# Normalising the late features on ScalarE, and a reordered entry into the first attention

### What is the reference?

```python
x = L0_attn_a_x                                   # (4, 1024, 256), float32
x = x + attn_a(layernorm(x), kernel, WO)          # 16 heads of 64
x = x + ffn(layernorm(x), w1, b1, w2, b2)         # 256 -> 1024 -> gelu -> 256
x = x + attn_b(layernorm(x), ...)                 # low-rank q, k, v, rotary positions
x = x + ffn(layernorm(x), w1, b1, w2, b2)

def attn_a(x, kernel, WO):
    q, k, v = (einsum("bsm,hmd->bhsd", x, kernel[i]) for i in range(3))
    scores = einsum("bhsd,bhtd->bhst", q, k) / (d * d * h)
    out = einsum("bhst,bhtd->bhsd", softmax(scores), v)
    return out.transpose(0, 2, 3, 1).reshape(b, s, d * h) @ WO[0]
```

### What was edited?

VectorE's normalisation of the late blocks goes to ScalarE as four activations with scale and bias; the statistics are taken one step earlier, and the two transposes of a block are spread over two steps. At the start of the features ScalarE normalises the second block. In the entry of the first attention, projected units alternate between two banks, ScalarE converts units 1 and 2 a place earlier in its order, the first values' projections and their copies come later, the row of ones in k2 is filled in the midst of the entry, and the late blocks of x are loaded in pairs over three windows of the entry. GpSimd splits wk before it clears q2 and splits wv.

```diff
     def load(self, sp, c):
+        sp.wait_ge(self.s_x[c % 2], 16 * (c // 2))
         sp.dma_start(self.x[:, c * BT:(c + 1) * BT, :],
-                     self.tiles[:, c * BT:(c + 1) * BT, :]).then_inc(self.s_x[min(c, 2)], 16)
+                     self.tiles[:, c * BT:(c + 1) * BT, :]).then_inc(self.s_x[c % 2], 16)
...
     def power(self, pool, c):
+        if c > 1:
+            pool.wait_ge(self.s_h, BT * (c - 1))
...
+    def apply_on_act(self, act, c, h):
+
+        norm = self.norms[c % 2]
+        act.wait_ge(norm.s_shift, c + 1)
+        for j in range(BT):
+            act.activation(h[:, j * E:(j + 1) * E], tile_of(self.x, c * BT + j), ACT.Identity,
+                           bias=norm.shift[:, j:j + 1], scale=norm.rstd[:, j:j + 1]).then_inc(self.s_h, 1)
...
             for c in range(2):
                 fa.stats(dve, c)
-            for c in range(2):
-                fa.apply(dve, c, h[:, c, :])
+            fa.shifts(dve, 0)
+            fa.apply(dve, 0, h[:, 0, :])
+            fa.shifts(dve, 1)
             for c in range(2):
                 for k in range(EC):
                     fa.low(dve, c, k, part(c, k, 0), part(c, k, 1), ps[:, c, k, :])
 
         @block.scalar
         def _(act):
+            act.wait_ge(fa.s_h, BT)
+            fa.apply_on_act(act, 1, h[:, 1, :])
...
+            places = {(2, 1): 0, (2, 3): 1, (3, 1): 2, (3, 2): 3} if rope is None else {(0, 3): 0, (1, 1): 1, (1, 3): 2, (2, 1): 3}
+            return places.get((u, b)) if first else None
 
         def first_v_kept(t, u, b):
 
             first = isinstance(t, int) and t == -1
-            return {(1, 1): 0, (1, 3): 1, (2, 1): 2, (2, 3): 3}.get((u, b)) if first else None
+            places = {(2, 3): 0, (3, 1): 1, (3, 2): 2, (3, 3): 3} if rope is None else {(1, 1): 0, (1, 3): 1, (2, 1): 2, (2, 3): 3}
+            return places.get((u, b)) if first else None
 
         def late_block(t, u, b, behind):
 
-            c = 4 * u + b + 2 - behind
-            return c if late is not None and isinstance(t, int) and t == 0 and 2 <= c < BLOCKS else None
+            if late is None or not isinstance(t, int):
+                return None
+            c = 16 * t + 4 * u + b + 3 - behind
+            return c if 2 <= c < BLOCKS else None
+
+        def in_entry(t, n):
+
+            return rope is None and isinstance(t, int) and 1 <= 8 * t + n <= 6
+
+        def unit_bank(t, n):
+
+            return ps_o[:] if in_entry(t, n) and n % 2 == 1 else ps_t[:, 0, :]
+
+        def entering(t):
+
+            return isinstance(t, int) and t == -1
+
+        def turned_at(t, u, b):
+
+            n = converted(u, b)
...
+            return {8: (8, 9), 9: (10,), 10: ()}.get(n, (n,)) if entering(t) and rope is None else (n,)
...
+            if isinstance(t, int) and 4 * t + w == 0 and b == 0:
+                pe.wait_ge(s_nat_l, 6)
...
-            pe.wait_ge(s_nat_l, due(t, 8, n))
+            pe.wait_ge(s_nat_l, due(t, 8, n - 1 if in_entry(t, n) else n))
...
-                mm = pe.matmul(ps_t[:, 0, :], w[:, wb * P:(wb + 1) * P], feat[:, fb + f, cols],
+                mm = pe.matmul(unit_bank(t, n), w[:, wb * P:(wb + 1) * P], feat[:, fb + f, cols],
...
-                n = late_block(t, u, b, 1)
+                n = late_block(t, u, b, 2)
                 if n is not None:
-                    late_transpose(pe, n, 0)
+                    late_transpose(pe, n, 1)
                 if live(t, 4, u, NGROUP):
                     scores(pe, t, u, b)
                 if live(t, 32, c + 1, 8 * NGROUP):
                     maxima(pe, t, c + 1)
+                n = late_block(t, u, b, 1)
                 if n is not None:
-                    late_transpose(pe, n, 1)
+                    late_transpose(pe, n, 0)
...
-                n = late_block(t, u, b, 2)
-                if n is not None:
-                    late.store(act, n, 1, late_parts[1])
-                n = late_block(t, u, b, 1)
-                if n is not None:
-                    late_high(act, n, 0)
+                turned, made = late_block(t, u, b, 2), late_block(t, u, b, 1)
+                if turned is not None:
+                    late.store(act, turned, 0, late_parts[0])
+                    late_high(act, turned, 1)
+                if made is not None:
+                    late.apply_on_act(act, made, late_h)
...
-                if n is not None:
-                    late.store(act, n, 0, late_parts[0])
-                    late_high(act, n, 1)
+                if made is not None:
+                    late_high(act, made, 0)
+                if turned is not None:
+                    late.store(act, turned, 1, late_parts[1])
...
-                    convert_hi(act, t, n)
+                    for m in turned_at(t, u, b):
+                        convert_hi(act, t, m)
...
+                if rope is None and entering(t) and (u, b) == (2, 1):
+                    flat = k2[:].rearrange("p a b c -> p (a b c)")
+                    act.wait_ge(s_const, 2)
+                    act.activation(flat[0:1, :], ones[0:1, 0:1].to_broadcast([1, 4 * S]), ACT.Copy).then_inc(s_init, 1)
...
-                made, turned = late_block(t, u, b, 0), late_block(t, u, b, 1)
+                measured, made, turned = (late_block(t, u, b, i) for i in range(3))
                 if turned is not None:
-                    late.low(dve, turned, 0, *late_parts[0], ps_t[:, 1, :])
-                if made is not None:
-                    late.stats(dve, made)
+                    late.low(dve, turned, 1, *late_parts[1], ps_t[:, 1, :])
+                if measured is not None:
+                    late.stats(dve, measured)
...
                     reduce(dve, t, c + 1)
-                if turned is not None:
-                    late.low(dve, turned, 1, *late_parts[1], ps_t[:, 1, :])
-                if made is not None:
-                    late.apply(dve, made, late_h)
+                if measured is not None:
+                    late.shifts(dve, measured)
                 if converting:
                     convert_lo(dve, t, n)
+                if made is not None:
+                    late.low(dve, made, 0, *late_parts[0], ps_t[:, 1, :])
...
+                if entering(t):
+                    sp.wait_ge(s_init, 2)
...
+            if late is not None and entering(t) and u > 0:
+                late_loads(sp, u)
+
+        def late_loads(sp, u):
+            for c in (2 * u, 2 * u + 1):
+                late.load(sp, c)
...
-            if late is not None:
-                for c in range(2, BLOCKS):
-                    late.load(sp, c)
-            sp.wait_ge(s_init, 2)
             run(sp, sp_window)
 
         @block.gpsimd
         def _(pool):
             pool.memset(ones[:], 1.0).then_inc(s_const, 1)
+            split(pool, 0, wq_r, wq_h[:, 0, :], wq_l[:, 0, :], s_wqr, s_unit, 0, s_wq, 0, 2)
+            split(pool, 0, wk_r, wk_h[:], wk_l[:], s_wkr, s_unit, 0, s_wk, 0, 2)
             pool.memset(q2[0:D, :, :, :].bitcast(F32), 0.0).then_inc(s_init, 1)
-            split(pool, 0, wq_r, wq_h[:, 0, :], wq_l[:, 0, :], s_wqr, s_unit, 0, s_wq, 0, 2)
             split(pool, -1, wv_r, wv_h[:], wv_l[:], s_wvr, s_vp, due(-1, 4, 4), s_wv, 1, 1)
...
-            act.wait_ge(s_const, 2)
-            act.activation(flat[0:1, :], ones[0:1, 0:1].to_broadcast([1, 4 * S]), ACT.Copy).then_inc(s_init, 1)
+            if rope is not None:
+                act.wait_ge(s_const, 2)
+                act.activation(flat[0:1, :], ones[0:1, 0:1].to_broadcast([1, 4 * S]), ACT.Copy).then_inc(s_init, 1)
```

More of the change, by code:

```diff
@@ L159, in __init__ @@
         self.tiles = x_in.rearrange("(n p) e -> p n e", p=P)
-        self.s_x = [sem("s_x0"), sem("s_x1"), sem("s_x_rest")]
+        self.s_x = [sem("s_x0"), sem("s_x1")]
         self.s_h, self.s_t, self.s_hi, self.s_lo = sem("s_h"), sem("s_t"), sem("s_hi"), sem("s_lo")
@@ L164, in load, with shifts @@
     def load(self, sp, c):
+        sp.wait_ge(self.s_x[c % 2], 16 * (c // 2))
         sp.dma_start(self.x[:, c * BT:(c + 1) * BT, :],
-                     self.tiles[:, c * BT:(c + 1) * BT, :]).then_inc(self.s_x[min(c, 2)], 16)
+                     self.tiles[:, c * BT:(c + 1) * BT, :]).then_inc(self.s_x[c % 2], 16)
     def stats(self, dve, c):
-        dve.wait_ge(self.s_x[min(c, 2)], 16 if c < 2 else 16 * (BLOCKS - 2))
+        dve.wait_ge(self.s_x[c % 2], 16 * (c // 2 + 1))
         self.norms[c % 2].stats(dve, 0, c, lambda j: tile_of(self.x, c * BT + j))
     def power(self, pool, c):
+        if c > 1:
+            pool.wait_ge(self.s_h, BT * (c - 1))
         self.norms[c % 2].power(pool, 0, c)
+    def shifts(self, dve, c):
+        self.norms[c % 2].shifts(dve, 0, c)
     def apply(self, dve, c, h):
-        self.norms[c % 2].shifts(dve, 0, c)
-        if c > 2:
-            dve.wait_ge(self.s_t, EC * c)
         for j in range(BT):
             self.norms[c % 2].apply(dve, j, h[:, j * E:(j + 1) * E], tile_of(self.x, c * BT + j)).then_inc(self.s_h, 1)
```

(44 more changed lines are left out.)

### What does the profiler show before the change?

One profiled execution on the slowest core, in us unless ns is written; L12 is line 12 of the kernel. 1 busy time (PEld: TensorE's weight loads), 2 busy tenths in 40 slices (PEclk: granted clock), 3 DMA queues, 4 the chain that ended last, 5 costly groups with the idle time before them and its releaser, 6 DMA issues. The chain is left out here.

```text
span 3788.7 us, 61346 instructions
## 1 busy us (share of the span) xinstructions
PE 3604.4 (95%) x17248; PEld 2338.4 (62%) x17248; DVE 2263.4 (60%) x2976; ACT 1677.7 (44%) x3216; POOL 2623.4 (69%) x1467
## 2 busy tenths in 40 slices
PE   6899999999999999997986999999999999999799
PEld 4566666666666666656873555656565656665488
DVE  5644444544444444445756777777777777777354
ACT  3344444444444444443543444444444444444354
POOL 3678777877777787773323777888787878887521
PEclk8899999999999999998997999999999999999899
DMA  5343443344334433411115444444444444444100
GB/s 144 107 90 76 103 89 84 78 104 89 79 78 111 87 78 82 89 40 33 45 56 107 82 83 104 86 86 86 105 86 85 86 105 86 86 86 83 37 18 28
DMA packets 422788, 309.55 MB, mean 82 GB/s; under 512 B 259088, under 2 KB 296848, under 8 KB 421776
## 3 DMA queue, kind: packets, MB, share of 16 engines
q1 hardware_dynamic: 415472, 284.68, 34.7%
q10 hardware_dynamic: 7200, 23.60, 2.0%
HBM read 86.26 MB, written 19.40 MB: 28 GB/s over the span
## 5 line engine op out<-in xcount | busy, mean ns | idle before, releaser
L997 POOL TENSOR_TENSOR a_rs<-a_rs,a_p 128x1024 f32<-128x1024 f32 x384 | 917.2, 2389 | 341.6 <-ACT a_p L888 324.2
L997 POOL TENSOR_TENSOR b_rs<-b_rs,b_p 128x1024 f32<-128x1024 f32 x384 | 916.1, 2386 | 272.5 <-ACT b_p L888 255.1
L911 DVE TENSOR_REDUCE a_nmax<-a_ps_x 128x1 fp32r<-128x1024 f32 x508 | 621.9, 1224 | 768.6 <-PE a_ps_x L662 765.0
L911 DVE TENSOR_REDUCE b_nmax<-b_ps_x 128x1 fp32r<-128x1024 f32 x508 | 622.0, 1224 | 364.9 <-PE b_ps_x L662 357.4
L888 ACT ACTIVATE a_p<-a_ps_s 128x512 f32<-128x512 f32 x1024 | 530.9, 607 | 411.4 <-PE a_ps_s L678 411.1
L888 ACT ACTIVATE b_p<-b_ps_s 128x512 f32<-128x512 f32 x1024 | 529.8, 607 | 358.9 <-PE b_ps_s L678 349.4
L694 PE MATMUL b_ps_o<-b_p,b_v 128*64 128x512 f32 x2048 | 467.7, 598 | 0.0
L694 PE MATMUL a_ps_o<-a_p,a_v 128*64 128x512 f32 x2048 | 467.7, 598 | 0.0
L677 PE MATMUL a_ps_s<-a_q,a_k 128*128 128x512 f32 x1024 | 419.8, 410 | 1.2 <-DMA a_q<-a_nmax 1.0
L677 PE MATMUL b_ps_s<-b_q,b_k 128*128 128x512 f32 x1024 | 417.3, 408 | 3.5 <-DMA b_q<-b_nmax 3.0
L678 PE MATMUL a_ps_s<-a_q,a_k 128*128 128x512 f32 x1024 | 407.7, 398 | 0.0
(11 more groups left out here) (177 smaller groups left out, 5509.1 us busy)
## 6 DMA issues: line engine op xcount, KB each, us to landing
a_q<-a_nat_h SPq DMA_DIRECT2D x250, 128.0 KB, 2.3
a_k<-a_nat_h SPq DMA_DIRECT2D x250, 128.0 KB, 2.4
b_q<-b_nat_h SPq DMA_DIRECT2D x250, 128.0 KB, 3.2
b_k<-b_nat_h SPq DMA_DIRECT2D x250, 128.0 KB, 3.2
a_rinv<-rows_a SPq DMA_DIRECT2D x128, 128.0 KB, 3.0
b_rinv<-rows_b SPq DMA_DIRECT2D x128, 128.0 KB, 3.3
a_q<-a_nat_l SPq DMA_DIRECT2D x125, 128.0 KB, 2.4
a_k<-a_nat_l SPq DMA_DIRECT2D x125, 128.0 KB, 2.4
```

The costliest lines, as they stand in the source:

```text
L911: dve.reduce_max(nmax[:, g % 2, head, qi:qi + 1], max_banks(t, c)[:, 0:2, :].rearrange("p a b -> p (a b)"), AX_X, negate=True).then_inc(s_ ...
L997: pool.tensor_tensor(out, out, p[:, bb, i, :], ALU.add).then_inc(s_sum, 1)
```

### What were the times without the change?

| | before |
|---|---|
| median of 3 | 3786.08 us |
| profiled execution | 3790.44 us, its span 3788.7 us |
| busy: PE, DVE, ACT, POOL | 3604.4, 2263.4, 1677.7, 2623.4 us |
| mean granted clock of TensorE | 0.976 |
| first scores (PE L677) | at 60.60 us |
| first scores of the third group | at 142.97 us |

### What was expected?

TensorE has no gap from about 140 us, so only the first attention's head counts. Late features -22 us (22.3 us of waits gone, 3 back, clock about 3 gained), entry +3: 3786 - 22 + 3 = 3767 us, range 3754 to 3780.

### Did it help?

New time over old: 0.9978, so close to no change.

The kernel with the change takes 3776.9 us, the median of 14 runs, beside 3784.97 us for the kernel before on the same chip: 0.9978 of it, 95% interval 0.9972 to 0.9985. That is 8.1 us less (5.7 to 10.6), where the prediction had 3767 us and 19 us less. The profiled executions lie further apart, 3775.96 us after and 3790.44 us before: the one of before is slower than each of the 14 runs of its kernel (3781.59 to 3788.3 us).

What follows compares the result with a forecast made beforehand.

Steps and rivals of the forecast that it cites:

- That the head is carried to the end: From about 140 us on: TensorE has no gap, so what the first attention's head gains or loses stays to the end.
- The waits for the normalisation: Where six blocks are normalised between the first scores: the transposes' 22.3 us of waits for VectorE, in six, should go.
- What comes back in the late steps: Between the first scores: normalisation ahead of ScalarE's exponentials delays each step's fourth score; an estimated 3 us comes back.
- The clock: Same stretch between the first scores: TensorE's granted clock, 0.66 in one window, gains about 3 us from fewer gaps.
- The entry: Entry of the first attention: gains and losses, with shift transfers and first scores some 3 us later; sum +3 us.
- the wait for the stacked queries: In the entry: the second bank and later loads of x shorten this 2.6 us wait.
- The start of the features: Before the entry: ScalarE and VectorE share the two blocks, TensorE's transposes set the pace; effect nothing.
- The rival: Values' projections delay maxima some 12 us, late ScalarE chain grows as long as the replaced waits: 3796 us; chance of slower 0.05.

### Why was the prediction partly right and the gain too large?

**The main cause.** The change is faster, 0.9978 (0.9972 to 0.9985), because TensorE no longer waits for VectorE to normalise the late blocks: 22.3 us in six waits before, none after. The late steps, from the first scores to those of the third group, went from 82.37 to 65.81 us. With the late steps of the change alone on the kernel before, it took 3768.43 us beside 3787.22, a ratio of 0.9952 (0.9939 to 0.9966); with the reordered entry alone it was slower, 1.0010 (1.0001 to 1.0019). So the late steps gave all of the gain, and the entry took part of it back. The gain is smaller than forecast because more waits came back in the late steps than the prediction allowed for (10.4 us, not 3) and because the first scores came 5.6 us later, not 3. The two parts measured alone would leave 15 us of gain, and the change has 8.1: the product of their ratios is 0.9962, and their intervals are wide enough to reach 0.9978, so no run shows what the rest is.

**That the head is carried to the end: consistent with the runs.** The prediction took what is gained before 140 us as gained at the end, since TensorE has no gaps behind it. The third group's first scores come 10.95 us earlier and the kernel is 8.1 us faster (5.7 to 10.6); for the late steps alone it was 17.1 and 18.8 us. In the two traces the lead is not lost further on: it is 13.4 us at the 61st of the 64 groups and 14.9 us at the end. But the profiled execution of the kernel before was 5.5 us slower than the median of its runs, and in the kernel with the reordered entry alone the distance to the trace of before jumps from 0.7 to 4.1 us between the 45th and the 49th group, where both run the same code. So the 2.9 us between 10.95 and 8.1 stay open and are no more than such scatter.

**The waits for the normalisation: right.** The prediction said that all 22.3 us would go, and they did. Two things did it. With the normalisation left on VectorE but in the changed order (statistics a step earlier, transposes spread), 6.0 us of them were left and the late steps took 73.74 us, so the order alone gave 8.6 us and the move to ScalarE 7.9 us. The prediction named the set of four normalisations that took 7.20 us but not what made it slow. In the changed order a set took 1.38 us where GpSimd idled, and 6.11 us at 119.63 us, where GpSimd was busy from 113.68 us on; the slowest single instruction of a long set took 2.43 us, and in the kernel before 2.53 us, where the others took 0.41 us and an addition of GpSimd 2.39 us. The Trainium skill's page SBUF — State Buffer, section Who interferes with whom, says that a VectorE instruction in a mode with two ports and a GpSimd instruction exclude each other for a whole instruction; by that rule, the trace agrees: 2.53 us is one addition of 2.39 us and little more. Which mode the normalisation ran in, the trace does not show.

**What comes back in the late steps: the step that failed.** The prediction said that an estimated 3 us would come back, as the normalisation stands ahead of the exponentials on ScalarE and delays the fourth tile of scores in each step. The mechanism was right and the size was not: it was 10.4 us, in seven waits of TensorE's fourth tile of scores. No row stood behind the 3 us; six sets at the 1.5 us that the prediction itself gave a set would be 9 us, if nothing hides them. It looked at ScalarE's free time (14.8 of 20 us) in pricing the move and not at what stands behind what: high part, normalisation, four exponentials, one after the other, and TensorE's fourth tile behind the first exponential. Putting the exponentials ahead of the normalisation moved the wait to the transposes (13.4 us) and made the late steps 5.4 us longer, so exchanging the two gives nothing back. That this chain alone sets the length of a step is not shown: ScalarE was busy 39.07 of the 65.81 us, and waited itself 11.4 us for transposes and 6.0 us for stores. Also a set of four took 2.06 us on ScalarE, not the 1.5 us scaled from a plain copy of 0.38 us. The Trainium skill's page ScalarE: Activation LUTs, section What ACT_TABLE_LOAD costs, has about 93 ns more for each operand that differs by partition. These activations have two such operands, where the copy has none; by that rule, the trace agrees: a single one is recorded with 0.59 us beside 0.38 us.

**The clock: right in kind, a little low.** The prediction had 3 us from fewer gaps. TensorE's busy time over the same 225 products fell by 4.4 us, from 57.90 to 53.50, at a granted clock of 0.90 after 0.81. Between them lies the kernel in the changed order with VectorE's normalisation, 55.60 us at 0.86; the late steps alone had 51.27 us at 0.95. The sum of the late steps is 22.3 us of waits gone, less 10.1 us of gaps that are new, and 4.4 us of busy time: 16.6 us, not 22.

**The entry: right in sign, low.** The prediction had +3 us, for projections of the values that hold the first maxima back. The first scores came 5.6 us later than before; 3.7 us of that lie behind the later start of the attention, and with the entry alone it was 3.8 us. The part between the first and the eighth maximum grew by 7.1 us: VectorE idled 2.4 us more before the second, 4.30 us before the sixth and 0.40 us before the eighth, each time behind a projection of the values, and the sixth because that projection waited 2.26 us for ScalarE to empty its bank. With these projections placed earlier the idle time before the sixth was gone and the eight maxima took 13.5 us instead of 17.3. The first maximum came at 44.06 us after 44.72, in spite of the later start, but that is less than it scatters. The prediction also had the wait for the stacked queries shorter than 2.6 us; it was 4.7 us, though the conversion behind it came 3.5 us earlier.

**The start of the features: a step that failed.** The prediction had nothing there, as TensorE's transposes would set the pace. ScalarE's table load of 1.28 us moved from 2.06 us, where it was hidden behind the load of x, to 11.84 us, behind the wait for VectorE, and TensorE stood 1.72 us; the attention started 1.9 us later. With the start put back, the attention started 2.0 us earlier, the first scores came 0.8 us earlier and the third group 1.0 us, and the time could not be told from the change's (0.9972 beside 0.9978). So the pace was not the transposes', but no run shows a price in time.

**The range and the rival.** 3776.9 us lies inside 3754 to 3780, but by its upper part: 8.1 us of gain where 19 was forecast, and a ratio only just outside the 0.2% that the prediction gave a chance of 0.12. The rival, that the values' projections and ScalarE's chain would together cost more than the waits, had the right two mechanisms: they cost 7.1 us before the first scores and 10.4 us behind them, some 17 us, and 3796 us would have needed about 19 us more.

### What carries over to other kernels?

When work moves from a busy engine to an idle one, price the chain that it joins, not the free time of its new engine: list what must follow what within one step, and add the durations. Before moving it, try the old engine at another place in the order: here half of what the late steps gained came with the order alone, and the same four instructions took 1.4 or 6 us according to what a neighbour engine did. In a start-up phase, keep filler work that needs another engine's hand to free its buffer away from the products that the chain is waiting for. Look where the first function's table load falls; here that moved the start of the attention by 2 us, though not the time by anything that could be measured.

### What did the runs show of the hardware that was not expected?

- ScalarE's table load of 1.28 us can fall ahead of a wait or behind it. In the kernel before, the first function stood behind one wait (for the transposes) and the load came at 2.06 us, ahead of it; in the change it stood behind two waits for VectorE and the load came at 11.84 us. What decides between the two, no run shows.
- One set of four 128x256 normalisations on VectorE took from 1.37 to 7.20 us in these traces, the long ones with GpSimd's additions and splits at the same time.
- The entry scatters by about 2 us between executions of the same code: the first maximum came at 44.06, 44.46 and 46.00 us in three kernels that are alike up to there, behind the landing of the stacked keys. So a difference of 1 us in the first scores of two single traces cannot be told from scatter.
